# Last normalisation, absolute values and top-8 moved group by group into the second attention of a two-layer decoder, with other stage beginnings and ends

## The chip, the cores and the metric

One core of a Trainium2 chip runs the kernel. The metric is the time of one execution on the device in microseconds (us); three runs of the kernel before have the median 955.39.

## The reference

Six residual steps on x, 2048 tokens (8 sequences of 256) of width 256, each on a layer norm of x: a gated linear recurrence in both directions, a cross attention, a gated feed-forward, a state-space layer, a second cross attention with a mask, and a quantised feed-forward:

```
x = x + L0_attn(norm(x));  x = x + L0_xattn(norm(x), ctx, ctx)
x = x + L0_ffn(norm(x));   x = x + L1_attn(norm(x))
x = x + L1_xattn(norm(x), ctx, mask)
h = norm(x) * g + b
amax = quantile(abs(h), 0.995)     # over all 2048 x 256 values
out = x + ffn2(gelu(ffn1(round(h * 127 / amax))))
```

Each attention has 16 heads of width 16 over 256 keys. The change concerns the start, both attentions and the way from the second attention to the quantile.

## The kernel before

Tokens lie on the 128 partitions in 16 tiles; four tiles (512 tokens, two sequences) are a group, `NG = 4` groups in all. Everything is float32. PSUM has eight banks of 512 values (`ps[:, 0:8, :]`). Each engine runs its own program in the order written; semaphores join them, and nothing is reordered.

**Start.** VectorE (DVE) takes statistics and scales group by group (`layer_norm(0)`), TensorE transposes each group (`transposes`, L1138) into two banks, ScalarE (ACT) applies gelu (L440), and DVE copies the same banks (L660). Then TensorE runs the products with the first matrix (`features`, L1145). One DMA brings all nine matrices.

**An attention** (`attention`, once for each layer) goes through a list of jobs (`attention_jobs`), which gives every engine its order. A unit is four heads of one batch (sequence), 32 units in all; the four heads lie on different 32-row groups of the array, so their matmuls can run at once.
- P1: scores of one head, only for their row maxima (TensorE L1226, then DVE `tensor_reduce` L708). P1 run four units ahead of P2 (`LEAD`), in banks 0 to 2 (ring x).
- MT: row maxima transposed and added to the queries (L1236, DVE L712).
- P2: the scores again, transposed (L1231), in banks 3 to 5 (ring y); ACT takes the exponential (L500).
- O: probabilities times values (L1242), copied by ACT (L506). OT: transposed back (L1248), divided by the sums on DVE (L716, L721). XT: transposed (L1253), copied by ACT (L509). PJ: the projection (L1258), added to x by DVE (L726). These four and MT share banks 6 and 7 (ring z).

`attention_order` gives each job its bank and the job that held it before; TensorE waits until that one is drained. Behind PJ of every odd batch DVE takes the statistics of the next norm for a group (`ln_stat`, L616, L620). The queries of the second attention come from `padded` (L1338), four products of two matmuls for each group, in the order `Q1_ORDER`, T for a group's transposes and Q for its products.

**From the second attention to the quantile.** Behind the last PJ, DVE scales all four groups (`ln_scale`, L634). TensorE transposes them, and ACT writes h5T with the norm's weight and bias in the same instruction (L565). DVE computes the same once more with tokens on the partitions (two `tensor_tensor` passes of four, L1102), ACT takes absolute values (L571), and DVE the largest eight of each 128 (32 `max`, L1112). With all of them, and h5T, the search for the quantile starts (`sample`, its first `max` is L833).

Of the kernel before, what the change touches and what calls it, by code (L numbers as in the profile page):

```python
# [5 lines left out]
P = 128  # L6
D = 256
KD = D // P
NB = 8
S = 256  # L10
TOK = NB * S
NT = TOK // P
# [53 lines left out]
def attention_jobs():  # L66
# [23 lines left out]
    for u in range(units):  # L90
        b, hg = u // HG, u % HG
        jobs += scores(u, (0, 1))
        if u:
            jobs.append(("O", (u - 1) // HG, (u - 1) % HG))
        jobs += scores(u, (2, 3))
# [8 lines left out]
def attention_order():  # L104
# [3 lines left out]
    for job in attention_jobs():  # L108
        kind = job[0]
        ring = RING[kind]  # L110
# [3 lines left out]
        table[job] = (n, bank, k, held.get(bank))  # L114
# [23 lines left out]
Q_PER_GROUP = (2, HG)  # L138
Q1_ORDER = (("T", 0), ("T", 1), ("Q", 0), ("T", 2), ("Q", 1), ("T", 3), ("Q", 2), ("Q", 3))
LN3_ORDER = (("N", 0), ("N", 1), ("T", 0), ("N", 2), ("T", 1), ("U", 0), ("N", 3), ("T", 2), ("U", 1), ("U", 2), ("T", 3), ("U", 3))  # L140


def decoder(nc, x_in, ctx_v, ctx_k, ctx_T, mask_row, mask_pt, cols_in, rows_in, ident_in,
# [7 lines left out]
    with es:  # L151
# [99 lines left out]
        h5 = slots(1).rearrange("p (t d) -> p t d", t=NT)  # L251
        ln_rows = wB[:, 0:2 * D].rearrange("p (r d) -> p r d", r=2)
        xn_f = xn[:, :, :].rearrange("p t d -> p (t d)")
        CANDS = [xn_f[:, 0:TOK * KD // CHUNK[0] * TOP], xn_f[:, 0:TOK * 8 // CHUNK[1] * TOP]]
# [24 lines left out]
        ident_loaded, cols_loaded, consts_loaded, wA0_loaded, wout_loaded, ffn_loaded = (sem(n) for n in ("ident_loaded", "cols_loaded", "consts_loaded", "wA0_loaded", "wout_loaded", "ffn_loaded"))  # L279
# [36 lines left out]
        def _(sp):  # L316
            sp.dma_start(ident[:, :], ident_in).then_inc(ident_loaded, 16)
            for g in range(NG):
# [3 lines left out]
            sp.dma_start(wA[:, :, :, :], wA0_in.rearrange("w (k p) m -> p w k m", p=P)).then_inc(wA0_loaded, 16)  # L322
# [114 lines left out]
        def _(act):  # L437
            for g in range(NG):
                act.wait_ge(tr_done, g + 1)
                nc.scalar.activation(xgT[:, :, tok(g)], pair(g), ACT.Gelu_apprx_tanh).then_inc(xg_done, 1)  # L440

# [49 lines left out]

            def attention(n):
                s, A = att[n], ATT[n]
                for (kind, b, h), (i, bank, k, _) in ORDER.items():
                    if kind == "P2":
                        u = b * HG + h // 4
                        act.wait_ge(s["y_filled"], i + 1)
# [1046 lines left out]
```

## Time and profile before

| | |
|---|---|
| median of three runs | 955.39 us (949.25 to 957.08) |
| profiled execution | 955.1 us, span 953.3 us |
| mean granted TensorE clock | 0.945 |
| TensorE busy | 846.0 us, 89% of the span |
| DVE, ACT, GpSimd busy | 492.8, 372.3, 118.5 us |

Times in the rows are us from the span's start. A row of a timeline is an engine's run of like instructions: when it starts, how long it lasts, how many (x), and in brackets how long the engine stood before it and what ended that. The granted clock is 1.00 at 2.4 GHz and 0.50 at 1.2 GHz. TensorE shows nearly every matmul here as two.

### The profile page before, as it was taken

The page shows a single profiled execution, that of the slowest core. Times are in us where ns is not written, and L with a number is a line of the kernel's source. Part 1 is how long each engine was busy: PE and PEld are TensorE (multiplying, and loading weights), DVE is VectorE, ACT ScalarE, POOL GpSimd, SP SyncE. Part 2 cuts the span into 40 slices and gives each one's busy share as a digit, 9 for nine tenths or more (in the row PEclk, how much of TensorE's full clock was granted, in tenths as well). Part 3 has the DMA queues.
Part 4 walks back from the last instruction along what each step waited for, and adds up shares of the span by engine and source line. Part 5 has one row for each costly group of instructions (what it writes and reads, how often), then busy time and mean ns, then how long its engine had stood idle before and what let it go on. Part 6 is the DMA issues. An engine that isn't in the chain of part 4 may idle for free.

```text
span 953.3 us, 13228 instructions
## 1 busy us (share of the span) xinstructions
PE 846.0 (89%) x5437; PEld 539.6 (57%) x5437; DVE 492.8 (52%) x1051; ACT 372.3 (39%) x599; POOL 118.5 (12%) x137
## 2 busy tenths in 40 slices
PE   4999998999999899999689999999999999931936
PEld 3444357666666564447554867784666666630415
DVE  7022988678776402222222223272467777378775
ACT  2345833365656331110114212114256556642553
POOL 4920012130000000000113010310022000000000
PEclk9999999699999999999889999999789999985978
DMA  9000352000000200000012000000000000000002
GB/s 323 7 0 1 145 205 69 1 2 2 2 1 1 90 0 1 0 1 0 1 66 90 1 0 1 6 1 1 11 2 2 1 2 2 1 1 1 1 1 89
DMA packets 15885, 26.94 MB, mean 28 GB/s; under 512 B 1104, under 2 KB 11984, under 8 KB 15056
## 3 DMA queue, kind: packets, MB, share of 16 engines
q1 hardware_dynamic: 15312, 25.94, 7.8%
q8 instruction: 44, 0.72, 0.3%
q0 software_dynamic: 512, 0.13, 0.1%
q14 instruction: 17, 0.14, 0.0%
HBM read 23.88 MB, written 2.10 MB: 27 GB/s over the span
## 4 chain that ended last, share of the span: by engine, by line
PE 82%; DVE 13%; ACT 3%; issue 1%; DMA 0%; DVEq 0%; POOL 0%; SPq 0%; ACTq 0%
PE ps L1231 13%; PE ps L1145 10%; PE ps L1297 9%; PE ps L1242 7%; PE ps L1226 6%; PE ps L1155 6%; PE ps L1338 6%; PE ps L1320 5%; PE ps L1258 3%; PE ps L1236 2%; DVE stats L616 2%; PE ps L1138 2%; PE ps L1187 2%; PE ps L1248 2%; DVE xn L634 2%; PE ps L1280 2%
## 5 line engine op out<-in xcount | busy, mean ns | idle before, releaser
L708 DVE TENSOR_REDUCE arena<-ps 128x2 f32<-128x512 f32 x256 | 165.3, 687 | 91.0 <-PE ps L1226 90.6
L500 ACT ACTIVATE xn<-ps 128x512 f32<-128x512 f32 x256 | 139.4, 595 | 131.7 <-PE ps L1231 131.6
L1226 PE MATMUL ps<-arena 32*128 32x256 f32 x896 | 152.0, 427 | 2.4 <-DVE arena L708 2.3
L1231 PE MATMUL ps<-arena 32*128 32x256 f32 x896 | 141.2, 413 | 0.0
L1145 PE MATMUL ps<-arena,wA 128*128 128x512 f32 x256 | 114.2, 608 | 1.4 <-ACT arena L483 1.4
L1231 PEld LDWEIGHTS ps<-arena 32*128 32x128 f32 x896 | 93.0, 191 | 34.3 <-ACT xn L500 23.4
L1226 PEld LDWEIGHTS ps<-arena 32*128 32x128 f32 x896 | 102.6, 197 | 8.6 <-DVE arena L708 5.9
L1145 PEld LDWEIGHTS ps<-arena,wA 128*128 128x128 f32 x256 | 50.0, 197 | 63.2 <-issue 61.5
L1297 PE MATMUL ps<-arena,wB 128*128 128x512 f32 x192 | 82.6, 592 | 0.0
L1242 PE MATMUL ps<-xn,arena 128*32 128x256 f32 x1024 | 69.3, 389 | 0.0
L444 ACT ACTIVATE arena<-ps,cols 128x512 f32<-128x512 f32 x64 | 40.2, 687 | 62.3 <-PE ps L1145 62.3
L1297 PEld LDWEIGHTS ps<-arena,wB 128*128 128x128 f32 x192 | 36.4, 190 | 45.4 <-issue 45.4
L377 POOL TENSOR_SCALAR rstd<-mv 128x4 f32<-128x4 f32 x24 | 6.4, 268 | 424.8 <-DVE mv L620 424.8
L1338 PE MATMUL ps<-arena,wB 128*128 128x512 f32 x128 | 58.1, 598 | 1.1 <-ACT arena L483 1.1
L736 DVE TENSOR_TENSOR arena<-arena,ps 128x512 f32<-128x512 f32 x24 | 16.5, 689 | 82.1 <-ACT arena L524 82.1
L1138 PE MATMUL ps<-ident,xn 128*128 128x128 f32 x160 | 27.6, 341 | 31.0 <-DVE xn L634 31.0
L398 POOL TENSOR_TENSOR x<-x,rows 128x256 f32<-128x256 f32 x48 | 33.4, 726 | 123.1 <-ACT xn L500 113.3
L1242 PEld LDWEIGHTS ps<-xn,arena 128*32 128x32 f32 x1024 | 26.9, 110 | 33.2 <-issue 13.9
L1138 PEld LDWEIGHTS ps<-ident,xn 128*128 128x128 f32 x160 | 24.3, 179 | 35.3 <-issue 32.2
L1155 PE MATMUL ps<-wB,arena 128*128 128x256 f32 x192 | 42.6, 383 | 0.0
L483 ACT ACTIVATE arena<-ps 128x1024 f32<-128x1024 f32 x12 | 12.0, 1029 | 74.4 <-PE ps L1138 74.4
L654 DVE TENSOR_TENSOR x<-x,ps 128x1024 f32<-128x1024 f32 x12 | 14.6, 1219 | 50.9 <-PE ps L1155 50.9
(221 smaller groups left out, 1208.6 us busy)
## 6 DMA issues: line engine op xcount, KB each, us to landing
arena<-in_ctx_k SPq DMA_DIRECT2D x2, 2048.0 KB, 7.6
arena<-in_ctx_v SPq DMA_DIRECT2D x2, 2048.0 KB, 12.6
wA<-in_w_rglru SPq DMA_DIRECT2D x1, 2304.0 KB, 12.6
x<-in_x SPq DMA_DIRECT2D x4, 512.0 KB, 5.8
arena<-in_ctx_T SPq DMA_DIRECT2D x1, 2048.0 KB, 7.8
xn<-in_w SPq DMA_DIRECT2D x2, 1024.0 KB, 6.9
out_x<-x SPq DMA_DIRECT2D x4, 512.0 KB, 3.5
wB<-in_w_gate_up SPq DMA_DIRECT2D x1, 1536.0 KB, 11.4
```

The lines of the kernel that those rows point to most:

```text
L444: last = nc.scalar.activation(dst[:, m, tok(g)], ps[:, 2 * g + m, :], func, bias=bias[:, m:m + 1], scale=scale)
L500: nc.scalar.activation(probs[:, u % 2, :, h % 4, :], ps[:, bank, :].rearrange("p (k q) -> p k q", k=2), ACT.Exp, scale=DH ** -0.5 if n els ...
L708: nc.vector.tensor_reduce(A["m"][:, h // 8, :, h // 4 % 2, HP * (h % 4) + R_MAX], ps[:, bank, :].rearrange("p (q k) -> p q k", q=2), AX.X, ...
L1138: last = nc.tensor.transpose(ps[:, 2 * g + k, t * P:(t + 1) * P], xn[:, TG * g + t, k * P:(k + 1) * P], ident[:, :])
L1145: last = nc.tensor.matmul(ps[:, 2 * g + m, :], w[:, k, m * P:(m + 1) * P], src[:, k, tok(g)], start=(k == 0), stop=(k == KD - 1))
L1155: last = nc.tensor.matmul(ps[:, 2 * at + t // 2, (t % 2) * D:(t % 2 + 1) * D], src[:, k, t0:t0 + P], w[:, k, :], start=(k == 0), stop=(k = ...
L1226: last = nc.tensor.matmul(ps[:, bank, qt * S:(qt + 1) * S], q[:, qt * P:(qt + 1) * P], k, start=True, stop=True)
L1231: last = nc.tensor.matmul(ps[:, bank, kt * S:(kt + 1) * S], k[:, kt * P:(kt + 1) * P], q, start=True, stop=True)
L1242: last = nc.tensor.matmul(ps[HP * j:HP * j + HP, bank, 0:S], A["v"][:, 2 * b + kt, 4 * h + j, :], probs[:, u % 2, kt, j, :], start=(kt == ...
L1297: last = nc.tensor.matmul(ps[:, 2 * g + w, :], w_gu[:, k, w, m * P:(m + 1) * P], xn2T[:, k, tok(g)], start=(k == 0), stop=(k == KD - 1))
L1320: last = nc.tensor.matmul(ps[:, bank, m * width:(m + 1) * width], w[:, k, m * P:(m + 1) * P], rhs[k], start=(first and m == 0 and k == 0), ...
L1338: last = nc.tensor.matmul(ps[:, bank, :], w[:, k, c, :], src[:, k, tok(g)], start=(k == 0), stop=(k == KD - 1))
```

## The change

Five things are changed.
- Start: the product of group 0 with the first matrix comes after the transposes of group 1 (`LN0_ORDER`); that matrix has its own DMA, issued between two input groups; ACT makes the copy that DVE made.
- Ends of both attentions: in the last four units all four P2 come ahead of O, two of them in ring x.
- Start of the second attention: Q0 and Q1 use banks 0 to 3, Q2 and Q3 banks 4 to 7, and the first 12 jobs of the attention (`EARLY`, all P1) stand between the products of Q2 and Q3.
- Second attention: behind PJ of batches 2, 4 and 6 DVE normalises groups 0, 1 and 2 from x (`affine`, eight `scalar_tensor_tensor`), and behind batches 4 and 6 it takes the top-8 of groups 0 and 1 (`tops`); ACT takes absolute values behind XT of batches 3, 5 and 7 (`absolute`).
- After it only group 2's top-8 and group 3's norm, absolute values and top-8 are left; TensorE transposes h5 itself, and ACT copies it to h5T with one instruction for a group.

```diff
+        jobs += scores(u, (0, 1) if u + LEAD < units else (0, 1, 2, 3))
         if u:
             jobs.append(("O", (u - 1) // HG, (u - 1) % HG))
-        jobs += scores(u, (2, 3))
+        if u + LEAD < units:
+            jobs += scores(u, (2, 3))
...
+        ring = "x" if kind == "P2" and b == NB - 1 and h % 4 >= 2 else RING[kind]
...
+Q_PER_GROUP, X_BANKS_FREE = (2, HG), (NG - 1, NG // 2)
+EARLY = 3 * HG
+LN0_ORDER = (("T", 0), ("T", 1), ("U", 0), ("T", 2), ("T", 3), ("U", 1), ("U", 2), ("U", 3))
...
+                if g == 1:
+                    sp.dma_start(wA[:, 0, :, :], w_rows[:, 0, :, :]).then_inc(wx_loaded, 16)
...
                 nc.scalar.activation(xgT[:, :, tok(g)], pair(g), ACT.Gelu_apprx_tanh).then_inc(xg_done, 1)
+                nc.scalar.activation(xn0T[:, :, tok(g)], pair(g), ACT.Copy).then_inc(xn0T_done, 1)
...
+            def absolute(p):
+                at = 2 * p % (2 * TG)
+                act.wait_ge(h5_step, 2 * p + 2)
+                if p >= TG:
+                    act.wait_ge(h5_top, p - TG + 1)
+                nc.scalar.activation(h5_abs_at[:, at:at + 2, :], h5[:, 2 * p:2 * p + 2, :], ACT.Abs).then_inc(h5_abs, 1)
...
+                        if n and b % 2 and b >= 3:
+                            absolute(b - 3)
+                            absolute(b - 2)
...
             for g in range(NG):
...
+                if g == NG - 1:
+                    absolute(2 * g)
+                    absolute(2 * g + 1)
+                transposed(5, h5T, h5_done, g)
...
+            def affine(g):
+                dve.wait_ge(ln_rows_loaded, 16)
+                dve.wait_ge(ln_rstd, 5 * NG + g + 1)
+                for p in (2 * g, 2 * g + 1):
+                    for t in (2 * p, 2 * p + 1):
+                        last = nc.vector.scalar_tensor_tensor(out=h5[:, t, :], in0=x[:, t, :], scalar=mv[:, t, 0:1], in1=ln_rows[:, 0, :],
+                                                              op0=ALU.subtract, op1=ALU.mult)
+                    last.then_inc(h5_step, 1)
+                    dve.wait_ge(h5_step, 2 * p + 1)
+                    for t in (2 * p, 2 * p + 1):
+                        last = nc.vector.scalar_tensor_tensor(out=h5[:, t, :], in0=h5[:, t, :], scalar=rstd[:, t:t + 1], in1=ln_rows[:, 1, :],
+                                                              op0=ALU.mult, op1=ALU.add)
+                    last.then_inc(h5_step, 1)
+
+            def tops(g):
+                for p in (2 * g, 2 * g + 1):
+                    dve.wait_ge(h5_abs, p + 1)
+                    for t in (2 * p, 2 * p + 1):
+                        for c in range(D // CHUNK[0]):
+                            i = (t * (D // CHUNK[0]) + c) * TOP
+                            last = nc.vector.max(CANDS[0][:, i:i + TOP], h5_abs_at[:, t % (2 * TG), c * CHUNK[0]:(c + 1) * CHUNK[0]])
+                    last.then_inc(h5_top, 1)
...
                         if b % 2:
                             ln_stat(norm, b // 2)
+                        elif n and b >= 2:
+                            affine(b // 2 - 1)
+                            if b >= 4:
+                                tops(b // 2 - 2)
...
+            tops(NG - 2)
+            affine(NG - 1)
+            tops(NG - 1)
...
-                pe.wait_ge(xnT_done, 2 * NG + max(g + 1, 2))
+                pe.wait_ge(xnT_done, 2 * NG + (2 if g < 2 else NG))
                 for c in range(HG):
...
-                    padded(g, c, qk_w[:, :, 0], xn4T, HG * (g == NG - 1) + c, q1_mm)
+                    padded(g, c, qk_w[:, :, 0], xn4T, HG * (g // 2) + c, q1_mm)
+                    if g >= 2:
...
+                        at = HG * (g - 2) + c
+                        attention(1, proj_w, list(ORDER)[at * EARLY // 8:(at + 1) * EARLY // 8])
```

TensorE's order at the start of the second attention, before: the last transposes (L1138), the products of Q2 and Q3 (L1338), then P1 (L1226), MT (L1236) and the first P2 (L1231).

```order
L1138 MATMUL ps<-ident,xn 128x128 x8
L1338 MATMUL ps<-arena,wB 128x512 x16
L1226 MATMUL ps<-arena 128x256 x24
L1236 MATMUL ps<-ident,arena 128x128 x4
L1226 MATMUL ps<-wA,arena 128x256 x8
L1231 MATMUL ps<-arena 128x256 x2
```

The same place now; L1163 is the transposes, L1365 the products, L1253 P1.

```order
L1163 MATMUL ps<-ident,xn 128x128 x8
L1365 MATMUL ps<-arena,wB 128x512 x2
L1253 MATMUL ps<-arena 128x256 x2
L1365 MATMUL ps<-arena,wB 128x512 x2
L1253 MATMUL ps<-arena 128x256 x4
```

This goes on in turn, one P1 and two P1 between the products, until Q3 and 12 P1 are through; then MT, the last four P1 of batch 0 and P2 follow as before.

TensorE's order at the end of an attention, before: the second attention's last two units (P2 L1231, O L1242), with the PJ of batch 6 (L1258) and the OT of batch 7 (L1248).

```order
L1231 MATMUL ps<-arena 128x256 x4
L1242 MATMUL ps<-xn,arena 32x256 x8
L1231 MATMUL ps<-arena 128x256 x4
L1253 MATMUL ps<-ident,arena 128x128 x4
L1231 MATMUL ps<-arena,wA 128x256 x4
L1242 MATMUL ps<-xn,arena 32x256 x8
L1231 MATMUL ps<-arena,wA 128x256 x4
L1258 MATMUL ps<-wB,arena 128x256 x4
L1242 MATMUL ps<-xn,arena 32x256 x8
L1248 MATMUL ps<-ident,arena 128x128 x8
```

The same two units now, P2 L1258, O L1269, XT L1280, PJ L1285, OT L1275.

```order
L1258 MATMUL ps<-arena 128x256 x8
L1269 MATMUL ps<-xn,arena 32x256 x8
L1280 MATMUL ps<-ident,arena 128x128 x4
L1258 MATMUL ps<-arena,wA 128x256 x8
L1269 MATMUL ps<-xn,arena 32x256 x8
L1285 MATMUL ps<-wB,arena 128x256 x4
L1269 MATMUL ps<-xn,arena 32x256 x8
L1275 MATMUL ps<-ident,arena 128x128 x8
```

P2 stand in fours, and the first O of a unit behind all of them.

DVE's order in the second attention, before: from the addition of batch 4's PJ (L726) to the next OT, with P1's reductions (L708) and MT's addition (L712).

```order
L726 TENSOR_TENSOR x<-x,ps 128x512
L708 TENSOR_REDUCE arena<-ps 128x2 x4
L712 TENSOR_TENSOR arena<-arena,ps 128x2x256
L708 TENSOR_REDUCE arena<-ps 128x2 x4
L716 RECIPROCAL rsum<-ps 128x16
```

The same place now: the addition (L763), `affine` (L714, L719), `tops` (L730), and then the reductions (L745).

```order
L763 TENSOR_TENSOR x<-x,ps 128x512
L714 SCALAR_TENSOR_TENSOR arena<-x,mv,wB 128x256 x2
L719 SCALAR_TENSOR_TENSOR arena<-arena,rstd,wB 128x256 x2
L714 SCALAR_TENSOR_TENSOR arena<-x,mv,wB 128x256 x2
L719 SCALAR_TENSOR_TENSOR arena<-arena,rstd,wB 128x256 x2
L730 MAX arena<-wA 128x8 x8
L745 TENSOR_REDUCE arena<-ps 128x2 x4
```

Sixteen instructions stand ahead of the reductions here, eight behind batch 2, and behind batch 6 sixteen stand ahead of OT's division of batch 7.

## Rows read from the trace of the kernel before

**Rows 1.** The page's part 4: share of the last-ending chain by engine.

```profile
PE 82%; DVE 13%; ACT 3%; issue 1%; DMA 0%; DVEq 0%; POOL 0%; SPq 0%; ACTq 0%
```

**Rows 2.** Windows: stretch, length, busy time of each engine, PEclk (granted clock), DMA.

```profile
675.00:688.00 13.00, 11.48 (x66) 8.68 (x65) 9.63 (x15) 1.79 (x2) 0.00 (x0) 0.72 0.06 20
688.00:697.00 9.00, 9.00 (x64) 6.88 (x66) 5.41 (x9) 3.01 (x6) 0.00 (x0) 0.50 0.01 2
...
844.00:848.00 4.00, 3.73 (x19) 3.76 (x20) 4.00 (x14) 1.65 (x3) 0.49 (x1) 0.57 0.01 4
```

**Rows 3.** Timeline, TensorE, start: transposes of groups 2 and 3.

```profile
16.28 3.68 PE L1138 MATMUL ps<-ident,xn 128*128 128x128 f32 x16 [1.03 <-DVE xn L634]
```

**Rows 4.** Timeline, TensorE, start of the second attention: Q2 and Q3, P2, O.

```profile
660.88 13.90 PE L1338 MATMUL ps<-arena,wB 128*128 128x512 f32 x32
...
687.66 0.79 PE L1231 MATMUL ps<-arena 32*128 32x256 f32 x1
...
696.31 1.73 PE L1242 MATMUL ps<-xn,arena 128*32 128x256 f32 x16
```

**Rows 5.** Timelines of the same stretch: ACT's copy of group 3, DVE's first reductions.

```profile
661.08 1.02 ACT L483 ACTIVATE arena<-ps 128x1024 f32<-128x1024 f32 x1 [0.18 <-PE ps L1138]
...
675.88 5.82 DVE L708 TENSOR_REDUCE arena<-ps 128x2 f32<-128x512 f32 x9 [26.39 <-PE ps L1226]
```

**Rows 6.** Chain that ended last, second attention, batches 0 to 2: start, duration, what.

```profile
715.24 1.02 PE ps L1248 x8
...
727.84 0.41 PE ps L1231
728.94 0.58 PE ps L1236 x4
...
732.96 1.02 PE ps L1248 x8
...
746.68 1.13 PE ps L1226 x4
...
751.59 1.02 PE ps L1248 x8
```

**Rows 7.** Timeline, DVE, behind the projection of batch 1.

```profile
743.51 0.69 DVE L726 TENSOR_TENSOR x<-x,ps 128x512 f32<-128x512 f32 x1 [0.61 <-PE ps L1258]
744.23 1.41 DVE L616 BATCH_NORM_STATS2 stats<-x 128x6 f32<-128x256 f32 x4
...
745.97 2.57 DVE L708 TENSOR_REDUCE arena<-ps 128x2 f32<-128x512 f32 x4
```

**Rows 8.** Timeline, TensorE, last batch of the second attention and the transposes behind it.

```profile
816.12 1.14 PE L1231 MATMUL ps<-arena 32*128 32x256 f32 x8
817.19 1.07 PE L1242 MATMUL ps<-xn,arena 128*32 128x256 f32 x16
...
834.76 1.06 PE L1248 MATMUL ps<-ident,arena 128*128 128x128 f32 x8 [0.59 <-ACT arena L506]
...
838.31 1.96 PE L1258 MATMUL ps<-wB,arena 128*128 128x256 f32 x8 [0.78 <-ACT arena L509]
844.27 5.35 PE L1138 MATMUL ps<-ident,xn 128*128 128x128 f32 x32 [3.99 <-DVE xn L634]
```

**Rows 9.** Timeline, ACT, the same batch: two exponentials.

```profile
817.29 1.09 ACT L500 ACTIVATE xn<-ps 128x512 f32<-128x512 f32 x2 [1.93 <-PE ps L1231]
```

**Rows 10.** Timelines, DVE: the first layer's scan; the last top-8; the search's beginning.

```profile
107.50 1.24 DVE L685 TENSOR_TENSOR_SCAN arena<-arena 128x256 f32<-128x256 f32 x2
...
857.22 6.29 DVE L1112 MAX8 xn<-arena 128x8 f32<-128x128 f32 x32
863.53 0.23 DVE L833 MAX8 rows<-xn 128x8 f32<-128x64 f32 x1
...
868.77 0.48 DVE L862 SCALAR_TENSOR_TENSOR xn<-xn,rows 128x256 f32<-128x256 f32 x1
869.16 0.16 DVE L863 SCALAR_TENSOR_TENSOR rows<-rows,ps 128x8 f32<-128x8 f32 x1
```

More of the change, by code:

```diff
@@ L113, in attention_order @@
         bank = BANKS[ring][n % len(BANKS[ring])]
-        table[job] = (n, bank, k, held.get(bank))
+        table[job] = (n, bank, k, held.get(bank), ring)
         held[bank] = job
@@ L562, in _ @@
             for g in range(NG):
-                act.wait_ge(tr_done, 5 * NG + g + 1)
-                for m in range(KD):
-                    last = nc.scalar.activation(h5T[:, m, tok(g)], ps[:, 2 * g + m, :], ACT.Identity,
-                                                bias=cols[:, C_LNB + m:C_LNB + m + 1], scale=cols[:, C_LNG + m:C_LNG + m + 1])
-                last.then_inc(h5_done, 1)
-            for g in range(NG):
-                tl = slice(TG * g, TG * (g + 1))
-                act.wait_ge(h5_step, NG + g + 1)
-                nc.scalar.activation(h5[:, tl, :], h5[:, tl, :], ACT.Abs).then_inc(h5_abs, 1)
+                if g == NG - 1:
+                    absolute(2 * g)
+                    absolute(2 * g + 1)
+                transposed(5, h5T, h5_done, g)
             def sign_counts(n, rnd):
@@ L657, in _ @@
             layer_norm(0)
-            for g in range(NG):
-                dve.wait_ge(xg_done, g + 1)
-                nc.vector.tensor_copy(xn0T[:, :, tok(g)], pair(g)).then_inc(xn0T_done, 1)
             dve.wait_ge(cols_loaded, 16)
@@ L1134, in _, with transposes @@
         def _(pe):
-            def transposes(n, g):
+            def transposes(n, g, src=xn):
                 for k in range(KD):
                     for t in range(TG):
-                        last = nc.tensor.transpose(ps[:, 2 * g + k, t * P:(t + 1) * P], xn[:, TG * g + t, k * P:(k + 1) * P], ident[:, :])
+                        last = nc.tensor.transpose(ps[:, 2 * g + k, t * P:(t + 1) * P], src[:, TG * g + t, k * P:(k + 1) * P], ident[:, :])
                 last.then_inc(tr_done, 1)
@@ L1159, in _ @@
             pe.wait_ge(ident_loaded, 16)
[L1160 to L1171 removed]
+            for kind, g in LN0_ORDER:
+                if kind == "T":
+                    pe.wait_ge(ln_done, g + 1)
+                    transposes(0, g)
+                else:
+                    pe.wait_ge(wx_loaded, 16)
+                    pe.wait_ge(xg_done, g + 1)
+                    pe.wait_ge(xn0T_done, g + 1)
+                    features(g, wA[:, 0], xgT, u_mm)
+            pe.wait_ge(wA0_loaded, 16)
+            for g in range(NG):
+                pe.wait_ge(u_done, g + 1)
+                features(g, wA[:, 4], xgT, u_mm)
             for d in range(2):
@@ L1204, in _, with attention @@
                 last.then_inc(tr_done, 1)
-            def attention(n, w):
+            def attention(n, w, jobs):
                 s, A = att[n], ATT[n]
@@ L1211, in drained @@
                     pe.wait_ge(s[job[0] + "_done"], ORDER[job][2] + 1)
-                for job, (_, bank, _, before) in ORDER.items():
+                for job in jobs:
+                    _, bank, _, before, ring = ORDER[job]
                     kind, b, h = job
@@ L1264, in _ @@
             pe.wait_ge(wout_loaded, 16)
-            attention(0, wout)
+            attention(0, wout, list(ORDER))
             pe.wait_ge(wA1_loaded, 16)
@@ L1404, in _ @@
             pe.wait_ge(v1_done, 2 * NG)
-            pe.wait_ge(mask_placed, 16 * H)
-            attention(1, proj_w)
+            attention(1, proj_w, list(ORDER)[EARLY:])
             for g in range(NG):
                 pe.wait_ge(resid[4], NB)
-                pe.wait_ge(ln_done, 5 * NG + g + 1)
-                transposes(5, g)
+                pe.wait_ge(h5_step, TG * (g + 1))
+                transposes(5, g, h5)
             pe.wait_ge(h5_done, NG)
```

74 lines of the change are left out of this document (23 added, 51 removed).

## The prediction

> **What bounds the kernel now.** I read the chain of work that ended last first: TensorE carries 82% of it and VectorE (DVE) 13% [rows 1]. So a saving on DVE or ScalarE (ACT) counts only where TensorE waits for it. Then I went through the timelines of the five places that the diff touches, and asked in each what TensorE waits for.
>
> The profiled run took 955.1 us (span 953.3); the median of the runs shown is 955.39, so a sum made against this run needs no shift. The runs spread over 8 us, so about 1% is what a measurement of this kernel can tell from no change.
>
> **Start (+1.0).** Before, TensorE stands for 1.03 us ahead of the transposes of group 2 [rows 3]. Now the product of group 0 with the first matrix stands there; its inputs are ready, since group 0's gelu and the copy now behind it on ACT (1.02 us, as the copy in [rows 5]) end before group 1's transposes do. Later products find theirs too, and the 256 KB loaded between two input groups come long before they are used. The bounds are 0 and 1.03; I take 1.0. The four copies taken off DVE are worth nothing more, since DVE waits for the gates there.
>
> **End of the first attention (+3.1).** In the last four units no row-max matmuls (P1) are left, and a block of two heads' scores (P2) takes 817.19 - 816.12 = 1.07 [rows 8], while a block of four heads, two P1 and two P2, takes 728.94 - 727.84 = 1.10 [rows 6]. Four P2 in one block save 2 x 1.07 - 1.10 = 1.04 a unit, 4.2 in four: the upper bound. ACT holds some of it back: its exponentials take 1.09 a pair [rows 9], 2.2 a unit, and the copy of O now comes behind all four. I walk it on the second attention's clock, which has the same rows: block 28 runs 816.1 to 817.2, its exponentials to 819.4; block 29, behind MT, 818.9 to 820.0, exponentials to 822.2, and then O's copy (an estimated 0.4) to 822.6, for whose bank the second OT of batch 6 now waits (1.0 us, new); block 30 823.2 to 824.3; block 31 825.9 to 827.0, its exponentials, behind XT's copy, 827.5 to 829.7; the last O 830.1 to 831.1, its copy, and OT starts at 831.65. Before it starts at 834.76 [rows 8]: 3.1 saved. The lower bound is half of 4.2, if every second block waits as block 30 does.
>
> **Start of the second attention (+4.2).** Q2 now uses banks 4 to 7, which hold the transposes of groups 2 and 3, so it waits for ACT's copy of group 3: 661.08 + 1.02 = 662.1 [rows 5] instead of 660.88 [rows 4], a loss of 1.2. Between its eight pairs of matmuls stand one or two P1. Matmuls of one head alone took 1.13 [rows 6], and two heads at once 1.07 [rows 8], so a slot costs 1.1 and the stretch takes 13.9 + 8 x 1.13 = 22.9, to 685.0. Then MT (0.6) and four P1 follow, which DVE drains at 5.82 / 9 = 0.65 each [rows 5]: the first P2 comes at 687.4, against 687.66 before [rows 4]. So the moved matmuls themselves gain next to nothing. The gain is in what follows: before, the granted clock falls in this stretch (0.72 in 675 to 688) and is 0.50 from 688 to 697, the lower level of 1.2 GHz [rows 2], and the first P2 to the first O take 696.31 - 687.66 = 8.65 [rows 4]. At the full 2.4 GHz the same work goes at DVE's pace: six reductions (3.9), one MT addition (0.7, as the addition in [rows 7]) and hand-overs, some 5.0. O comes at 692.4 instead of 696.3. I take 4.2 with O's own faster pass, less a little for what DVE has still to catch up. Bounds: 0.3, if the clock falls here too, and 4.8.
>
> **The moved normalisation: what it costs inside (-8.2).** The affine step of one group is eight scalar_tensor_tensor of 128x256 with two waits on its own results. The nearest row took 0.48 alone, and the next instruction began 0.39 behind it [rows 10]: 8 x 0.40 + 0.25 = 3.45. A group's top-8 are eight max8 at 6.29 / 32 = 0.197 [rows 10]: 1.58. In the changed order they stand behind the additions of batches 2 (affine alone), 4 and 6 (both, 5.03), ahead of P1's reductions. What such a block costs is seen before: behind odd batches the statistics occupy DVE for 745.97 - 744.23 = 1.74 [rows 7], and TensorE, which has three banks for P1 and goes in order, stands until the first reduction ends: that batch takes 751.59 - 732.96 = 18.63 instead of 732.96 - 715.24 = 17.72 [rows 6], 0.91 more. So 0.83 of a block is hidden and the rest is not: 3.45 costs 2.6 at batch 2, 5.03 costs 4.2 at batch 4. Two absolute values on ACT (1.0 together, by half of the 1.02 copy each [rows 5]) push the next exponentials back: 0.3 at two places, 0.6. And after a stand of 3.99 TensorE came back to a granted clock of 0.57 [rows 2, 8]; the stand at batch 4 is about as long, for which I take 0.8 (bounds 0 and 1.7, half of such a stretch).
>
> **The end (+12.0).** The early end of the blocks is eaten by DVE: batch 6's projection, between block 31 and the last O, ends at 830.0 and its addition (0.69, [rows 7]) at 830.7, so the block behind that lasts to 835.75, while OT is full at 831.65 + 1.06 = 832.7 [rows 8]. In the rows before, OT's start to the last projection's end takes 838.31 + 1.96 - 834.76 = 5.5 [rows 8]; DVE comes in some 0.65 after the start, so that end moves from 840.27 to 840.6, and with TensorE back from 4.6 idle, at the low clock for a while, to 841.4. Behind it: addition 0.7, statistics 1.74 [rows 7], top-8 of group 2 1.58, under which GpSimd makes the reciprocal root, affine of group 3 3.45, its eight transposes (a quarter of 5.35 [rows 8], 1.3), ACT's copy 1.0, hand-overs 0.2: the search starts at 851.5. Before, its first max8 starts at 863.53 [rows 10]. What is late last is h5T of group 3, no longer the top-8. From there on nothing changes.
>
> **Sum.** 1.0 + 3.1 + 4.2 - 2.6 - 4.2 - 0.6 - 0.8 + 12.0 = 12.1; 955.1 - 12.1 = **943.0 us**. Of the 13.5 us of DVE work that leaves the end, about 10 stay exposed at three places; what is gained comes mostly from the fuller ends and starts.
>
> **A rule against it.** The scalar_tensor_tensor row at 0.48 has two float32 operands from SBUF of 256 elements, but it reads one tensor twice [rows 10]. The nearest row with two different ones, the scan, takes 1.24 / 2 = 0.62 for as many [rows 10]; that is my upper bound, and I take the row of the operation itself. The Trainium skill (Vector Engine (DVE) Microarchitecture Reference, Points that are easy to get wrong) says that this form with two non-bf16 SBUF sources halves its throughput. No row here has the exact form; by the rule the steps would go near the scan's 0.62 and the sum would be rival 1's 950 instead of 943.
>
> **Rivals.**
> 1. *The affine steps go at the scan's rate.* 8 x (0.62 - 0.40) = 1.8 more in each of four groups, all of it exposed: 943.0 + 7 = 950. For it: two different operands; against it: the operation's own row. Chance 0.12.
> 2. *The clock falls at the start of the second attention all the same*, since four P1 and the first P2 still go at DVE's pace there, as they did when it fell before. The 4.2 is then 0.3: 947. Chance 0.20.
> 3. *The blocks on DVE hide better*, because fewer P1 stand behind them than I count: without the 2.6, 4.2, 0.6 and 0.8 it is 935. Against it: the 0.91 behind the statistics. Chance 0.10.
> 4. *Slower:* the clock falls already between 662 and 685, where single P1 now alternate with the full matmuls. Each us of that stretch at the low level costs one more; all 22.9, and the 4.2 lost too, give 970. From 8 us of it on the change is a loss, from 17.5 on one by over 1%. For it: the fall to 0.72 on average while P1 alone were running [rows 2]; against it: full matmuls in every second place. The Trainium skill (TensorE: Matmul & The Clock Gate, A second HAM failure mode: psum-queue depth-cycling) describes a clock that drops back because TensorE idles briefly between groups of matmuls; by it this rival would be likelier. Chance 0.05.
>
> **How the numbers follow.** The forecast as summed has 0.53, with a range of its own from 938 to 947. The range takes in rivals 1 to 3, from 934 to 952. Faster by over 1% is under 945.6: 0.45 from the forecast, 0.10 from rival 3, 0.05 from rival 2, together 0.60. Slower by over 1%: 0.04, rival 4 and what I have not seen. The rest, 0.36, is within 1%.
>
> **What would show it.** Right: matmuls from group 1's transposes on without a hole; blocks of four P2 at the ends and OT some 3 us earlier in the first attention; clock 1.00 from 662 to the first O; stands of some 2.6 and 4.2 us behind the additions of batches 2 and 4; the first max8 of the search some 10 us behind the last projection (23.3 before). Wrong: affine instructions well off 0.40; no stands; a clock of 0.50 in the second attention's first 30 us; OT of batch 7 not held by DVE.

## The result, and the profile after

The changed kernel takes 944.29 us (median of 16 runs, 942.35 to 947.21), beside 953.73 for the kernel before; the ratio is 0.9908, with a 95% interval from 0.9887 to 0.993. So it is faster by a little under 1%. Its profiled execution took 942.85 us (span 941.0, mean granted clock 0.951), 12.3 less than the profiled execution before.

The sum came out at 943.0, but not because each term was right. This table cuts both spans at the same events: VectorE's (DVE's) additions of the projections (L726 before, L763 now), the first P1, the first product Q0 and the first `max` of the search. Stretches are in us.

| stretch | before | after | change | forecast |
|---|---|---|---|---|
| start to the first P1 of the first attention | 159.86 | 155.76 | -4.1 | -1.0 |
| to its first addition | 51.07 | 49.16 | -1.9 | 0 |
| to its last addition | 114.52 | 111.17 | -3.35 | -3.1 |
| to Q0 of the second attention | 319.85 | 318.74 | -1.1 | 0 |
| to its first addition | 80.48 | 77.38 | -3.1 | -4.2 |
| to batch 5's addition | 90.45 | 102.00 | +11.55 | +8.2 |
| to the search's first max8 | 47.30 | 36.26 | -11.0 | -12.0 |
| to the end | 89.77 | 90.53 | +0.8 | 0 |

**Start.** The first view is TensorE's timeline of the kernel after (columns as in the rows ahead); it answers to [rows 3].

```profile
13.21 1.97 PE L1163 MATMUL ps<-ident,xn 128*128 128x128 f32 x8 [0.96 <-DVE xn L649]
14.96 4.43 PE L1170 MATMUL ps<-arena,wA 128*128 128x512 f32 x8
19.23 1.91 PE L1163 MATMUL ps<-ident,xn 128*128 128x128 f32 x16
20.98 3.60 PE L1170 MATMUL ps<-arena,wA 128*128 128x512 f32 x8
```

Two things are to be seen: the stand ahead of group 2 is gone, as forecast, and the 16 transposes of groups 2 and 3 last 1.91 instead of the 3.68 of [rows 3]. The groups of instructions by form show it for one transpose (count | busy time, mean ns of one | idle before): it takes 421 ns before, in the window from 17.6 to 20,

```profile
L1138 PE MATMUL ps<-ident,xn 128*128 128x128 f32 x12 | 2.8, 421 | 0.0
```

and 272 ns after, from 19 to 21, behind a product instead of behind a stand.

```profile
L1163 PE MATMUL ps<-ident,xn 128*128 128x128 f32 x16 | 1.9, 272 | 0.0
```

The slow rate is not the transposes' own. Group 0's product, which now stands ahead of them, begins at it too: one of its matmuls takes 1061 ns from 14.5 to 15.5 and 592 from 17.5 to 18.5.

```profile
L1170 PE MATMUL ps<-arena,wA 128*128 128x512 f32 x1 | 1.1, 1061 | 0.0
...
L1170 PE MATMUL ps<-arena,wA 128*128 128x512 f32 x4 | 1.9, 592 | 0.0
```

**Start of the second attention.** Q2 starts late by its wait for ScalarE (ACT), as forecast, and the eight pairs of matmuls keep a pitch of 2.97 with one or two P1 between them (timeline of TensorE, then two windows with all engines' busy times, granted clock and DMA). The clock stays at 1.00 all through, where [rows 2] had 0.72 and 0.50.

```profile
651.70 1.98 PE L1365 MATMUL ps<-arena,wB 128*128 128x512 f32 x4 [1.11 <-ACT arena L492]
...
672.53 1.98 PE L1365 MATMUL ps<-arena,wB 128*128 128x512 f32 x4
```

```profile
660.00:680.00 20.00, 19.93 (x93) 10.76 (x93) 9.04 (x15) 5.71 (x9) 0.00 (x0) 1.00 0.04 13
680.00:700.00 20.00, 20.00 (x251) 14.01 (x251) 14.92 (x25) 12.65 (x25) 5.57 (x8) 1.00 0.01 2
```

**Inside.** DVE's block behind batch 2, from its timeline, lasts from 749.18 to the reduction at 752.59: 3.4 us, as summed.

```profile
749.18 0.87 DVE L714 SCALAR_TENSOR_TENSOR arena<-x,mv,wB 128x256 f32<-128x256 f32 x2
...
751.79 0.88 DVE L719 SCALAR_TENSOR_TENSOR arena<-arena,rstd,wB 128x256 f32<-128x256 f32 x2
752.59 1.88 DVE L745 TENSOR_REDUCE arena<-ps 128x2 f32<-128x512 f32 x3
```

TensorE's timeline and its windows (busy time, granted clock, DMA) show what it cost. The stand is 1.62 us, but behind it four P1 matmuls last 1.54, an O 1.94 instead of 1.07, and the granted clock is 0.50, the lower level of 1.2 GHz, for some 7 us. From batch 2's addition to batch 3's it takes 23.53 instead of 17.73: 5.8 more, where 2.6 was forecast. DVE's timelines have these additions, first of the kernel before, then of the kernel after.

```profile
762.14 0.69 DVE L726 TENSOR_TENSOR x<-x,ps 128x512 f32<-128x512 f32 x1 [0.61 <-PE ps L1258]
779.87 0.69 DVE L726 TENSOR_TENSOR x<-x,ps 128x512 f32<-128x512 f32 x1 [0.61 <-PE ps L1258]
...
748.57 0.69 DVE L763 TENSOR_TENSOR x<-x,ps 128x512 f32<-128x512 f32 x1 [0.61 <-PE ps L1285]
772.10 0.69 DVE L763 TENSOR_TENSOR x<-x,ps 128x512 f32<-128x512 f32 x1 [0.77 <-PE ps L1285]
```

```profile
753.33 1.54 PE L1253 MATMUL ps<-arena 32*128 32x256 f32 x4 [1.62 <-DVE arena L745]
...
757.88 1.94 PE L1269 MATMUL ps<-xn,arena 128*32 128x256 f32 x16
```

```profile
751.00:754.00 3.00, 1.38 (x15) 0.99 0.01 3
754.00:757.00 3.00, 3.00 (x19) 0.50 0.00 0
757.00:760.00 3.00, 3.00 (x32) 0.50 0.02 5
760.00:763.00 3.00, 3.00 (x36) 0.88 0.00 0
```

Behind batch 4 the block lasts 4.97, the stand 3.16, and the clock falls again, for a shorter time; batch 5's addition comes 23.48 behind batch 4's, 5.75 more.

```profile
797.03 1.13 PE L1253 MATMUL ps<-arena 32*128 32x256 f32 x4 [3.16 <-DVE arena L745]
```

```profile
797.00:800.00 3.00, 2.97 (x16) 0.71 0.00 0
800.00:803.00 3.00, 3.00 (x40) 0.72 0.00 0
```

**The end.** DVE's timeline, from batch 6's addition on; the rows answer to [rows 10].

```profile
827.81 0.69 DVE L763 TENSOR_TENSOR x<-x,ps 128x512 f32<-128x512 f32 x1 [6.05 <-PE ps L1285]
...
831.83 1.64 DVE L730 MAX8 arena<-wA 128x8 f32<-128x128 f32 x8
833.38 0.24 DVE L753 RECIPROCAL rsum<-ps 128x16 f32<-128x16 f32 x1
...
840.50 0.69 DVE L763 TENSOR_TENSOR x<-x,ps 128x512 f32<-128x512 f32 x1 [5.80 <-PE ps L1285]
...
844.59 0.88 DVE L714 SCALAR_TENSOR_TENSOR arena<-x,mv,wB 128x256 f32<-128x256 f32 x2
...
850.47 0.23 DVE L875 MAX8 rows<-arena 128x8 f32<-128x64 f32 x1 [0.79 <-ACT arena L492]
```

And TensorE's there: it stands 4.42 us for OT's division, and the last projection then goes at half speed, 3.75 instead of 1.96 in [rows 8].

```profile
829.36 1.06 PE L1275 MATMUL ps<-ident,arena 128*128 128x128 f32 x8 [0.59 <-ACT arena L523]
834.85 1.08 PE L1280 MATMUL ps<-ident,arena 128*128 128x128 f32 x4 [4.42 <-DVE arena L758]
836.71 3.75 PE L1285 MATMUL ps<-wB,arena 128*128 128x256 f32 x8 [0.78 <-ACT arena L526]
```

The last addition comes at 840.50 and the search 10.0 behind it, held by the copy of h5T, as the prediction had it. Note also the 6.05 us in which DVE does nothing ahead of batch 6's addition.

### The profile page after: what moved, and what is told of

Its sections match the earlier page's. It is cut to its first block, busy times and chain, and to the rows that moved or that the text cites. A ratio compares the mean times of both kernels' runs of the same rounds, so it can differ in the third digit from the quotient of the medians.

```text
span 941.0 us, 13245 instructions
## 1 busy us (share of the span) xinstructions
PE 839.3 (89%) x5437; PEld 531.1 (56%) x5437; DVE 489.2 (52%) x1055; ACT 372.0 (40%) x603; POOL 118.3 (13%) x137
## 4 chain that ended last, share of the span: by engine, by line
PE 79%; DVE 14%; ACT 3%; issue 2%; DMA 0%; DVEq 0%; POOL 0%; SPq 0%; ACTq 0%
PE ps L1258 12%; PE ps L1170 10%; PE ps L1324 9%; PE ps L1269 6%; PE ps L1253 6%; PE ps L1365 6%; PE ps L1180 6%; PE ps L1347 5%; PE ps L1285 3%; PE ps L1263 2%; DVE stats L631 2%; PE ps L1163 2%; DVE arena L697 2%; PE ps L1508 2%; PE ps L1307 2%
## 5 line engine op out<-in xcount | busy, mean ns | idle before, releaser
L745 DVE TENSOR_REDUCE arena<-ps 128x2 f32<-128x512 f32 x256 | 165.0, 687 | 89.8 <-PE ps L1253 89.4
L1253 PE MATMUL ps<-arena 32*128 32x256 f32 x896 | 152.9, 421 | 6.4 <-DVE arena L745 6.3
L1258 PE MATMUL ps<-arena 32*128 32x256 f32 x896 | 130.5, 409 | 0.0
L1253 PEld LDWEIGHTS ps<-arena 32*128 32x128 f32 x896 | 101.1, 195 | 18.4 <-DVE arena L745 12.6
L1258 PEld LDWEIGHTS ps<-arena 32*128 32x128 f32 x896 | 86.5, 189 | 31.3 <-ACT xn L517 20.7
L1324 PE MATMUL ps<-arena,wB 128*128 128x512 f32 x192 | 82.6, 592 | 0.0
L1269 PE MATMUL ps<-xn,arena 128*32 128x256 f32 x1024 | 69.7, 390 | 0.0
L1365 PE MATMUL ps<-arena,wB 128*128 128x512 f32 x128 | 60.1, 604 | 2.2 <-ACT arena L492 2.2
L492 ACT ACTIVATE arena<-ps 128x1024 f32<-128x1024 f32 x16 | 16.1, 1028 | 82.0 <-PE ps L1163 82.0
L1269 PEld LDWEIGHTS ps<-xn,arena 128*32 128x32 f32 x1024 | 27.0, 110 | 33.3 <-issue 11.9
L1163 PE MATMUL ps<-ident,xn 128*128 128x128 f32 x128 | 20.1, 316 | 25.8 <-DVE xn L649 25.8
L1180 PEld LDWEIGHTS ps<-wB,arena 128*128 128x128 f32 x192 | 37.4, 195 | 6.1 <-issue 1.0
```

The lines of the kernel that those rows point to most:

```text
L745: nc.vector.tensor_reduce(A["m"][:, h // 8, :, h // 4 % 2, HP * (h % 4) + R_MAX], ps[:, bank, :].rearrange("p (q k) -> p q k", q=2), AX.X, ...
L1163: last = nc.tensor.transpose(ps[:, 2 * g + k, t * P:(t + 1) * P], src[:, TG * g + t, k * P:(k + 1) * P], ident[:, :])
L1180: last = nc.tensor.matmul(ps[:, 2 * at + t // 2, (t % 2) * D:(t % 2 + 1) * D], src[:, k, t0:t0 + P], w[:, k, :], start=(k == 0), stop=(k = ...
L1253: last = nc.tensor.matmul(ps[:, bank, qt * S:(qt + 1) * S], q[:, qt * P:(qt + 1) * P], k, start=True, stop=True)
L1258: last = nc.tensor.matmul(ps[:, bank, kt * S:(kt + 1) * S], k[:, kt * P:(kt + 1) * P], q, start=True, stop=True)
L1269: last = nc.tensor.matmul(ps[HP * j:HP * j + HP, bank, 0:S], A["v"][:, 2 * b + kt, 4 * h + j, :], probs[:, u % 2, kt, j, :], start=(kt == ...
```

## The experiments

Theory A is the sum as predicted. Theory B, formed from the trace of after, is that a block on DVE also costs TensorE's clock, and that the move thereby loses what it gains.

### The move alone

Two kernels: no_norm is the changed kernel without the move, with the normalisation, absolute values and top-8 of before behind the last projection again,

```diff
-                        elif n and b >= 2:
-                            affine(b // 2 - 1)
-                            if b >= 4:
-                                tops(b // 2 - 2)
-                if n == 0:
-                    for g in range(NG):
-                        ln_scale(norm, g)
+                for g in range(NG):
+                    ln_scale(norm, g)
```

and norm_only has the move nearly alone.

```diff
-EARLY = 3 * HG
+EARLY = 0
-LN0_ORDER = (("T", 0), ("T", 1), ("U", 0), ("T", 2), ("T", 3), ("U", 1), ...
+LN0_ORDER = (("T", 0), ("T", 1), ("T", 2), ("T", 3), ("U", 0), ("U", 1), ...
-        jobs += scores(u, (0, 1) if u + LEAD < units else (0, 1, 2, 3))
+        jobs += scores(u, (0, 1))
-        if u + LEAD < units:
-            jobs += scores(u, (2, 3))
+        jobs += scores(u, (2, 3))
```

> The changed kernel with the last normalisation, absolute values and top-8 put back behind the second attention; the start, the ends of both attentions and the 12 early P1 stay. Theory A (the sum as predicted: the blocks inside cost 8.2, the end gives 12.0): 944.3 + 3.8 = 948.1 us. Theory B (a stand costs more than its own length, because TensorE comes back at the low clock; the trace of after shows 5.8 for each of the two blocks, 11.5 together): 944.3 + 13.2 - 1.0 - 11.5 = 945.0, and the two pairs of batches after batches 2 and 4 take 36.4 us each again.

> The changed kernel with the old order at the start, at the ends of the attentions and without the 12 early P1, so the moved normalisation nearly alone (the copy stays on ScalarE, and Q2 and Q3 stay in banks 4 to 7, which costs Q2 a wait of about 1.2). Theory A: 953.7 - 3.8 + 1.2 = 951. Theory B: 953.7 - 0.7 + 1.2 = 954, no gain over the kernel before.

Measured: without the move 941.21 us, ratio 0.989 (0.9848 to 0.9933); with the move nearly alone 958.11, ratio 1.0054 (1.0019 to 1.009), slower than the kernel before. Both are beyond what either theory expected, on theory B's side. The trace of norm_only agrees: from the first addition to batch 5's it loses 9.9 against the kernel before, and from there to the search it gains 7.1. DVE's timeline of the kernel without the move shows the old end:

```profile
823.89 0.69 DVE L765 TENSOR_TENSOR x<-x,ps 128x512 f32<-128x512 f32 x1 [4.57 <-PE ps L1299]
...
840.78 6.29 DVE L1151 MAX8 xn<-arena 128x8 f32<-128x128 f32 x32
847.10 0.23 DVE L872 MAX8 rows<-xn 128x8 f32<-128x64 f32 x1
```

The search stands 23.2 behind the last addition, as before, and still comes 3.4 us earlier than in the changed kernel (850.47), because the last addition comes at 823.89 instead of 840.50. To settle the sign, both ran side by side.

> The changed kernel once more, beside the next one on the same chip. Theory B (what a stand costs depends on whether the clock falls behind it): the two pairs of batches after batches 2 and 4 take 36.4 plus 2.65 or 5.8, and 36.4 plus 4.1 or 5.8 and more, and the times spread over several us; ratio 0.991.

> The kernel without the move once more, beside the one with it on the same chip. Theory A: it is 3.8 us slower than the changed kernel. Theory B: it is not slower, by its trace 3 us faster (the end costs 13.2, the two blocks 11.5 and the held last OT 4.6 with the move): ratio 0.988.

Measured: 944.98 with the move (ratio 0.9944, 0.992 to 0.9968), 941.81 without (0.9913, 0.9888 to 0.9938). The intervals overlap by a little, so the sign is likely and not certain by the times alone; the traces say where the 3.2 between the medians lie. From batch 5's addition to the search it takes 36.26 with the move and 44.9 without, so the move gives 8.6 there; from the first addition to batch 5's it costs 11.55. The difference is a loss of 3. The spread of several us that theory B expected for the changed kernel did not come: both blocks cost 5.8 again, and five of the six times lie within 0.5.

### What a block costs

In the kernel without the move, idle `max8` that nothing reads were put behind the additions of even batches.

```diff
+                        for j in range(BLOCK[n, b]):
+                            last = nc.vector.max(spare[:, 8 * (BEGUN[n, b] + j):8 * (BEGUN[n, b] + j) + 8], ident[:, :])
```

> The kernel without the move (normalisation behind the second attention) with idle work put in: 4, 8 and 13 max8 of 128x128 that nothing reads, behind the additions of batches 0, 2 and 4 of the first attention, and 18 and 24 behind batches 2 and 4 of the second, so blocks of 0.79, 1.58, 2.56, 3.55 and 4.73 us on VectorE at the place where the moved work stands in the changed kernel. From one addition to the next takes 17.73 there without a block. Theory A (0.83 hidden, the rest one to one): 17.73 plus 0, 0.75, 1.73, 2.72, 3.90. Theory B (a long stand also costs the clock): the short blocks the same, and from some length on some 3 us more, with a clock of 0.50 behind the block (the trace of after has 23.5 for blocks of 3.45 and 5.03).

Measured, in a single execution of 960.51 us (DVE's timeline, the blocks of 4, 8, 18 and 24):

```profile
206.67 0.87 DVE L771 MAX8 spare<-ident 128x8 f32<-128x128 f32 x4
...
243.03 1.64 DVE L771 MAX8 spare<-ident 128x8 f32<-128x128 f32 x8
...
758.31 3.57 DVE L771 MAX8 spare<-ident 128x8 f32<-128x128 f32 x18
...
797.21 4.73 DVE L771 MAX8 spare<-ident 128x8 f32<-128x128 f32 x24
```

From one addition to the next these take 17.73, 18.34, 20.28 and 24.58, and the block of 13 (2.61 us) 19.31. Against 17.73 that is 0, 0.61, 1.58 (for 2.61), 2.55 and 6.85 more. The first four follow theory A: a block's length less about 1.03 (0.83 was read from the statistics). The last follows theory B: by length 3.7, measured 6.85, and the clock behind it is 0.65, 0.50 and 0.71 in three windows of 3 us from 802 on.

The clearest pair came from the kernel without early P1 (below): there the same block of group 0 makes TensorE stand for the same 1.62 us, and the clock does not fall. TensorE's timeline and windows of that kernel:

```profile
756.16 1.12 PE L1253 MATMUL ps<-arena 32*128 32x256 f32 x4 [1.62 <-DVE arena L745]
```

```profile
757.00:760.00 3.00, 3.00 (x42) 1.00 0.02 5
760.00:763.00 3.00, 3.00 (x40) 1.00 0.00 0
```

That block costs 2.65 there (20.38 instead of 17.73) and 2.64 in norm_only, which is the 2.6 of the prediction, and 5.8 in the changed kernel, in both of its profiled executions, in old_start and in no_ends. So the summed price holds as long as the clock does. The length of the stand alone does not decide whether it holds: stands of 1.62 were followed by either level, while those of 2.84 and 3.16 were followed by the low one in all seven traces that have them. The early P1 alone do not decide it either: the ladder's kernel has them, and behind its block of 18 the clock stays at 1.00 after a stand as long.

```profile
762.53 1.12 PE L1275 MATMUL ps<-arena 32*128 32x256 f32 x4 [1.68 <-DVE arena L751]
```

What decides it stays open.

### Start, ends and early P1, one at a time

Each kernel is the changed one with one part undone: `LN0_ORDER` as above (old_start), the order and rings of the last four units (no_ends), `EARLY = 0` (no_early).

> The changed kernel with all four groups' transposes ahead of the first product again (the copies stay on ScalarE, the first matrix keeps its own DMA). By the sum: 1.0 comes back, 945.3. By the trace of after: the transposes of groups 2 and 3 go from 0.12 back to 0.23 each, so that the features end 3.2 later: 947.5.

Measured: 948.56, ratio 0.9958 (0.9924 to 0.9991). The transposes of groups 2 and 3 last 3.66 again, with a stand of 1.03, and take 416 ns each. By the medians the part is worth 4.3 us. The trace shows less: the products end 2.1 later than in after (102.06 instead of 99.95), not the 3.2 expected, since they go at the full rate from their first matmul on.

> The changed kernel with the old order in the last four units of both attentions (two P2, O, two P2). By the sum: the 3.1 of the first attention come back (the trace of after shows 3.4, from 24.09 to 20.72 for the last two additions), and nothing in the second, where OT is held by VectorE in either order: 944.3 + 3.1 to 3.4 = 947.5. Rival (the second attention's end gains too, 2.4 as in the kernel without the move): 950.

Measured: 953.68, ratio 1.0 (0.9966 to 1.0034). A miss: 9 us by the medians; its profiled execution (949.23) is 6.4 above that of after, and its trace shows 3.4 lost in each attention. That the last OT is held by DVE in either order doesn't make the second end worthless: the hold starts with batch 6's addition, and the fuller blocks bring that addition 3.4 earlier too (13.60 instead of 16.97 behind batch 5's). The rest of the medians' difference isn't explained by that trace.

> The changed kernel with the 12 early P1 behind the last product of Q3 instead of between its products. Theory A (the interleaving is worth what the clock loses without it, and the matmuls gain nothing themselves): the clock falls to 0.50 in some stretch between 670 and 700, and the time is 944.3 + 3 to 5 = 948. Rival (the clock was a matter of chance there, or the whole gain lies in the banks): 944 to 945.

Measured: 944.92, ratio 0.9928 (0.9898 to 0.9959), no difference that these runs can tell from after: a miss for theory A's 948. The clock falls without the interleaving, as theory A says (0.83 in 660 to 680, 0.91 in 680 to 700), but from Q0 to the first addition that costs only 1.5 (78.87 instead of 77.38); in norm_only, with the same order there, it is 0.66 in 680 to 700 and costs 2.7. And the block behind batch 2 was cheaper by 3.1, that behind batch 4 dearer by 1.4.

### A version that keeps the gain

If the blocks are the loss, the same instructions should stand where DVE has nothing to do: one affine instruction behind every fourth reduction, and the rest behind the last P1.

```diff
+                        at = b * HG + h // 4 - LEAD - 3 * HG
+                        if n and h % 4 == 3 and 0 <= at < 4 * HG:
+                            affine_step(at // 4, at % 4)
...
+                        if n and k == 2 * NB - 1:
+                            tops(0)
...
+                        if n and b == NB - 2 and h:
+                            affine(2)
+                            tops(1)
...
+                        elif n and b == NB - 2:
+                            tops(2)
```

The four places are behind P1's reductions (one instruction each), the last MT, the OT and the PJ of batch 6.

> The changed kernel with the same work on VectorE, but no block ahead of P1's reductions: the 16 affine instructions of groups 0 and 1 stand one by one behind every fourth row maximum of units 12 to 27, the top-8 of groups 0 to 2 and the affine step of group 2 behind the last P1, where the trace of after shows VectorE idle (2.06, 6.05, 5.80 us). Theory A (0.83 of a block is hidden, the rest costs one to one): single pieces of 0.44 are hidden, 8.2 and the 1.0 of the held OT come back: 935. Theory B (the clock is most of the price): 944.3 - 11.5 - 1.0 = 931.8, clock 1.00 from 710 to 815. Rival C (VectorE, 74% busy there, has no slack that can be used): every piece pushes the queue, 939 or more.

Measured: 930.95, ratio 0.9771 (0.973 to 0.9813): theory B. Two windows of 35 us, of this kernel and of after, show the same stretch: TensorE busy throughout at 1.00, DVE at 29.99 of 35 us.

```profile
745.00:780.00 35.00, 34.97 (x425) 23.01 (x428) 29.99 (x61) 20.47 (x41) 1.26 (x2) 1.00 0.01 2
```

```profile
745.00:780.00 35.00, 33.35 (x356) 20.95 (x348) 25.60 (x51) 17.66 (x36) 1.27 (x2) 0.90 0.00 1
```

Even batches take 17.73 again, odd ones, where the pieces begin behind the statistics, 19.0 instead of 18.63. From the first addition to batch 5's it takes 91.18 instead of 102.00, so 10.8 of the 11.55 are back. Rival C is out: DVE's slack can be used if it is taken in pieces.

The next step takes the last group's statistics, reciprocal root and affine step batch by batch (halves).

```diff
+                        if n and b >= NB - 2:
+                            half_stat(b)
+                            if b == NB - 2:
+                                tops(2)
...
+                        if n and b == NB - 1 and h:
+                            for i in range(4):
+                                affine_step(6, i)
```

> The spread kernel (930.95, ratio 0.977), and the statistics, reciprocal root and affine step of the last group taken batch by batch, so that batch 6's half is done while TensorE still works on batch 7. On the path behind the last projection 0.9 of statistics and 1.75 of affine step fall away: the first max8 of the search comes 8.2 behind the last addition instead of 10.9, and the time is 928.3 (ratio 0.974). Rival: the half steps of batch 6 hold the last OT as the block did in after, and nothing is gained: 931.

Measured: 930.58, ratio 0.9756 (0.9691 to 0.9822): the rival. The search does come 8.2 behind the last addition, but that addition comes 10.19 behind batch 6's instead of 7.36. TensorE's timeline shows the hold and the clock:

```profile
823.22 0.94 PE L1316 MATMUL ps<-ident,arena 128*128 128x128 f32 x4 [1.80 <-DVE arena L787]
824.94 3.75 PE L1321 MATMUL ps<-wB,arena 128*128 128x256 f32 x8 [0.78 <-ACT arena L532]
```

The one after it (fill) moves group 2's top-8 behind the last OT, and h5's transposes of groups 0 to 2 into TensorE's stands.

```diff
+H5T_BEHIND = {("O", 7, 3): 0, ("OT", 7, 1): 1, ("XT", 7, 0): 2}
...
+                    g = H5T_BEHIND.get(job) if n else None
+                    if g is not None:
+                        pe.wait_ge(s["P2_done"], NB * H)
+                        pe.wait_ge(h5_step, TG * (g + 1))
+                        transposes(5, g, h5)
```

> The kernel 'halves' (ratio 0.976), in which the last OT waited 1.80 us for VectorE and the last projection ran at the low clock (3.75 instead of 1.97): group 2's top-8 go behind the last OT, and the transposes of groups 0 to 2 from behind the last projection into TensorE's stands around the last OT and XT. If the hold and the low clock are what eats the gain of 'halves', the last addition comes 2 to 3 us earlier (behind the addition of batch 6 by 7.5 instead of 10.2) and the search 7.4 to 8.2 behind it: 927.5, ratio 0.973. Rival: the copies that ScalarE now makes there hold the projection instead: 930.5, ratio 0.976.

Measured: 925.99, ratio 0.976 (0.9733 to 0.9786). The last addition comes 7.60 behind batch 6's and the search 8.0 behind that, as expected. The transposes (L1202) fill the stands, and the projection runs at full speed:

```profile
819.26 1.04 PE L1314 MATMUL ps<-ident,arena 128*128 128x128 f32 x8
820.14 1.04 PE L1202 MATMUL ps<-ident,arena 128*128 128x128 f32 x8
821.39 0.63 PE L1319 MATMUL ps<-ident,arena 128*128 128x128 f32 x4 [0.21 <-DVE arena L791]
...
822.79 1.97 PE L1324 MATMUL ps<-wB,arena 128*128 128x256 f32 x8
```

Its median is the lowest of all kernels here, 4.6 under 'halves', but the ratios to the kernel before are alike (0.976 and 0.9756), so the times don't separate the two. In the traces it takes 627.98 from the first attention's first addition to the search, 2.9 less than in 'halves', as expected.

The last one splits the statistics of every group in both attentions.

```diff
+                        if not b % 2 and not (n and b == NB - 2):
+                            early_stat(norm, b)
```

> The kernel 'fill', and in both attentions the first half of a group's statistics (two of four instructions, 0.72 us) right behind the addition of the even batch instead of all four behind the odd one. If 1.03 of a block is hidden (as the ladder of idle blocks showed: 0.87 costs nothing, 1.64 costs 0.61), 0.72 is free and the 1.1 left behind odd batches cost about 0.1 to 0.3 instead of 0.90: four places, 2.4 to 3.2 us, ratio 0.970. If every piece costs its length, nothing is gained: ratio 0.973.

Measured: 930.51, ratio 0.979 (0.9769 to 0.981). A miss in the time, though the mechanism works: odd batches take 17.97 instead of 18.63 in the first attention and 18.35 instead of 19.0 in the second, 2.6 in four places. It is lost elsewhere, at lower clocks: before the edit begins to act, the first addition comes at 209.59 instead of fill's 204.83, and at the end of the first attention and behind it some 5.7 more are lost. Three windows of this kernel on TensorE; fill has 1.00 in the first two.

```profile
110.00:120.00 10.00, 7.01 (x14) 0.84 0.84 331
...
320.00:330.00 10.00, 8.02 (x27) 0.75 0.57 211
...
450.00:470.00 20.00, 14.15 (x56) 0.83 0.00 1
```

The first of these falls can't be the edit's, and halves has it too (0.84); ladder has all three (0.84, 0.75, 0.83) without this edit. Whether the edit brings the later two about here can't be told from these runs: its five times lie at 929.4 to 933.6, fill's at 925.2 to 931.1.

## Why the prediction was right, and where it was not

- **Start, +1.0: too small.** The stand of 1.03 was the lesser part. The prediction took the 3.68 us of [rows 3] as work that stays, but TensorE goes at a lower rate at first (421 and 1061 ns for a transpose and a matmul of a product, later 272 and 592). In the eleven traces of the new order the 16 transposes take 1.91 each time, and the low rate falls on group 0's product, which takes 4.3 to 5.6. So the gain differs from trace to trace: from the first transpose to the end of these products (the first matmul of L1187 before, L1213 now) it takes 89.5 to 90.8 in these eleven and 91.8 to 92.9 in three of the old order; here it is 3.2. What ends the low rate isn't shown. The remaining 0.9 up to the first P1, and the 1.9 and 1.1 of the two rows with forecast 0, have no part of the change in them; kernels with the same program up to there have the first attention's first addition anywhere from 204.5 to 209.6, with low-clock stretches of different place and length.
- **End of the first attention, +3.1: right** (3.35), by the steps given; the new wait of the second OT for ACT was 0.74 where 1.0 was estimated.
- **Start of the second attention, +4.2: mechanism right, size 3.1.** The clock stays at 1.00, and undoing the early P1 brings the fall back. Between P1 a pair of products takes 1.91 up to the next P1, where 13.90 / 8 = 1.74 was summed, so the first P2 comes 1.0 later behind Q0 than before and not 0.3 earlier; from there to the first O it takes 5.2, near the 5.0 of the sum. Against the kernel that has all other parts the early P1 are worth 1.5, and the times show nothing of it. Rivals 2 and 4 are out for this kernel. The Trainium skill (TensorE: Matmul & The Clock Gate, A second HAM failure mode: psum-queue depth-cycling) would have made rival 4 likelier; the trace, with 1.00 from 640 to 745 through alternating groups of matmuls, does not show it here.
- **Blocks inside, -8.2: the failed step.** The lengths were right (3.41, and 4.97 for affine and top-8 together, up to the next reduction), and so was the rule that the part beyond some 0.8 to 1.0 is paid one to one: 2.65 in two kernels. The term for the clock was too small: 0.8 behind batch 4 (bounds 0 and 1.7) and nothing behind batch 2, while in after the low clock followed both blocks, and they cost 5.80 and 5.75. Less 2.65 and 4.2 by the rule, the clock costs 4.7 instead of 0.8. The 0.6 for the absolute values isn't seen: in the spread kernel the odd batch that has them takes 18.99, one without them 19.00. By the sum the move alone was to gain 3.8; it loses some 3. Rival 3 is out.
- **Affine rate.** Two instructions take 0.87 to 0.88, one alone 0.47 in the spread kernel, near the 0.48 of [rows 10]. Rival 1 is out. The Trainium skill (Vector Engine (DVE) Microarchitecture Reference, Points that are easy to get wrong) has this form at half throughput with two non-bf16 SBUF sources; with two different float32 ones it costs no more here than with one tensor read twice, and neither comes near the 0.62 that the prediction took from that rule. Both forms have two such sources, so whether they go at half of some rate no run here shows.
- **The end, +12.0: 11.0**, with every step in its place: OT held, projection at the low clock, h5T late last. What the prediction did not work out is how much of it the fuller blocks would give without the move: 2.4 (44.9 against 47.3). So of the gain the move itself has 8.6, less than its 11.55 inside.

So the total came out right by luck: the start, the first attention's end and the two stretches put at 0 ahead of an attention's first addition and ahead of Q0 gave 6.4 more than forecast, and the blocks inside, the second attention's start, the end and what follows it gave 6.2 less. The sentence of the prediction that what is gained comes mostly from the fuller ends and starts held; by these runs all of it does.

## What to carry to other kernels

Moving work off the end paid here only where the engine that takes it had holes of its size: cut it into pieces that fit the holes (here 0.44 us behind every fourth reduction, and whole blocks only where nothing queues behind them), rather than putting it in one place. When summing, add to each new stand of TensorE the matmuls behind it at the lower clock as one end of the range, and look for rows that last long for their count, which may be work at a low rate. And credit each part against the kernel that has all the other parts, not against the one before.

## What the runs showed of the hardware that was not expected

The same block and the same stand of 1.62 us were followed by a granted clock of 0.50 for some 7 us in four profiled executions (two of the changed kernel, old_start, no_ends), and by 1.00 in those of no_early and norm_only, where the stand came behind another history. The granted clock of the windows can also miss a slow stretch: at the start it reads 1.00 while a transpose takes 421 ns and a product's matmul 1061, and still 1.00 when they take 272 and 592.
